# Softmax sums of causal attention: four 32-column products of ones in place of two of 64

**Profiler page.** One profiled execution on the slowest core, in us unless ns is written; L12 is line 12 of the kernel. 1 busy time (PEld: TensorE's weight loads), 2 busy tenths in 40 slices (PEclk: granted clock), 3 DMA queues, 4 the chain that ended last, 5 costly groups with the idle time before them and its releaser, 6 DMA issues.

```text
span 2424.1 us, 32461 instructions; the slowest of 8 cores (2412.7 to 2424.1 us)
## 1 busy us (share of the span) xinstructions
PE 2051.3 (85%) x10578; PEld 872.1 (36%) x10768; DVE 1029.3 (42%) x1617; ACT 1019.4 (42%) x1387; POOL 560.4 (23%) x717
## 2 busy tenths in 40 slices
PE   5898988879657777879999999677778799999995
PEld 3233333223223333334444444333433344444442
DVE  2455555444555665634311221456666343124213
ACT  0666666566734444554211211344546542222122
POOL 3334333231223333210000000133332101000101
PEclk9999999989878987789999999999887899999997
DMA  8031010020352220124444444322210247435942
GB/s 118 10 114 19 10 19 9 36 35 14 103 149 66 66 75 15 21 35 71 81 72 73 78 76 85 113 72 60 75 23 13 36 75 139 79 64 113 167 83 82
DMA packets 51665, 160.23 MB, mean 66 GB/s; under 512 B 7216, under 2 KB 11440, under 8 KB 49968
## 3 DMA queue, kind: packets, MB, share of 16 engines
q0 software_dynamic: 30080, 98.81, 24.5%
q1 hardware_dynamic: 21424, 59.34, 7.6%
HBM read 231.76 MB, written 16.78 MB: 103 GB/s over the span
## 4 chain that ended last, share of the span: by engine, by line
PE 71%; DVE 10%; issue 8%; ACT 6%; DMA 4%; DVEq 0%; POOL 0%; ACTq 0%; POOLq 0%; SPq 0%
PE PS L811 13%; PE PS L798 12%; PE PS L797 11%; PE PS L652 5%; PE PS L594 5%; PE PS L723 4%; PE PS L715 3%; PE PS L630 3%; PE PS L696 2%; PE PS L600 2%; PE PS L768 2%; PE PS L754 2%; DMA POOL<-w1P 2%; PE PS L607 1%; ACT POOL L1250 1%
## 5 line engine op out<-in xcount | busy, mean ns | idle before, releaser
L797 PE MATMUL PS<-HF,POOL 128*128 128x512 bf16 (+1 forms) x1353 | 514.5, 380 | 33.7 <-ACT HF L1334 26.1
L798 PE MATMUL PS<-HF,POOL 128*128 128x512 bf16 (+1 forms) x1408 | 534.6, 380 | 3.6 <-DMA POOL<-w1P 0.7
L1142 DVE SCALAR_TENSOR_TENSOR POOL<-PS,SMALL,POOL 128x512 bf16<-128x512 f32 (+1 forms) x176 | 132.1, 750 | 448.9 <-ACT POOL L1377 448.7
L811 PE MATMUL PS<-POOL 128*128 128x512 bf16 (+1 forms) x1379 | 315.4, 380 | 3.7 <-DMA POOL<-w2P 1.4
L1201 ACT ACTIVATE SQT<-PS,DS 128x1024 bf16<-128x1024 f32 (+1 forms) x231 | 252.0, 1121 | 128.4 <-DVE PS L888 65.6
L1377 ACT ACTIVATE POOL<-PS,SMALL 128x512 f32<-128x512 f32 (+1 forms) x176 | 120.9, 687 | 425.8 <-PE PS L798 425.7
L797 PEld LDWEIGHTS PS<-HF,POOL 128*128 128x128 bf16 (+1 forms) x1408 | 136.9, 97 | 209.6 <-issue 44.9
L888 DVE TENSOR_TENSOR PS<-PS,RS 128x768 f32<-128x768 f32 (+1 forms) x120 | 130.2, 1085 | 175.4 <-PE PS L630 168.8
L811 PEld LDWEIGHTS PS<-POOL 128*128 128x128 bf16 (+1 forms) x1408 | 132.2, 98 | 187.7 <-issue 44.1
L1250 ACT ACTIVATE POOL<-PS,DS 128x1024 bf16<-128x1024 f32 (+2 forms) x176 | 163.7, 939 | 85.2 <-PE PS L768 84.0
L798 PEld LDWEIGHTS PS<-HF,POOL 128*128 128x128 bf16 (+1 forms) x1408 | 137.5, 98 | 165.9 <-issue 1.9
(11 more groups left out here) (151 smaller groups left out, 2648.9 us busy)
## 6 DMA issues: line engine op xcount, KB each, us to landing
POOL<-w1P POOLq DMA_DIRECT2D x88, 512.0 KB, 5.2
POOL<-CSH SPq DMA_DIRECT2D x64, 512.0 KB, 3.7
POOL<-w2P POOLq DMA_DIRECT2D x32, 704.0 KB, 6.4
XT<-xT SPq DMA_DIRECT2D x4, 2048.0 KB, 13.3
x1spill<-XT SPq DMA_DIRECT2D x4, 2048.0 KB, 8.9
XT<-x1spill POOLq DMA_DIRECT2D x16, 512.0 KB, 9.5
outT<-XT SPq DMA_DIRECT2D x8, 1024.0 KB, 5.1
POOL<-wqkvP POOLq DMA_DIRECT2D x24, 256.0 KB, 4.4
```

The source lines that it names most:

```text
L797: e.matmul(a[0:aw], w[:, c, 0, 0:aw], rhs, start=c == 0, stop=c == 7)
L798: mm = e.matmul(g[0:aw], w[:, c, 1, 0:aw], rhs, start=c == 0, stop=c == 7)
L811: mm = e.matmul(y, w[0:kw, kk, :], k.MC[0:kw, kk, 512 * half:512 * half + 512], start=kk == 0, stop=kk == NK - 1)
L1142: e.scalar_tensor_tensor(k.MC[0:aw, kk, 512 * half:512 * half + 512], ffn_bank(k, th, i, 0)[0:aw], lnp(k, l, "b1a")[0:aw, kk:kk + 1], gelu ...
```

**Timings so far.**

| what | number |
|---|---|
| median of 3 runs | 2431.32 us |
| lowest, highest | 2424.33, 2597.69 us |
| the profiled execution's own time | 2425.66 us |
| its span (slowest core; the cores 2412.7 to 2424.1) | 2424.1 us |
| PE busy | 2051.3 us (85%), 10578 matmuls |
| PEld (weight loads, beside the matmuls) | 872.1 us (36%) |
| DVE, ACT, POOL busy | 1029.3 (42%), 1019.4 (42%), 560.4 us (23%) |
| chain that ended last | PE 71%, DVE 10%, issue 8%, ACT 6%, DMA 4% |
| of it on the changed line, L652 | 5% |

**Computes.**

```python
q = (x @ Wq).reshape(b, s, h, hd).transpose(0, 2, 1, 3)   # k, v alike; h = 16, hd = 64
a_k = rel_emb[clip(abs(j - i), 0, 16)]
scores = jnp.einsum('bhqd,bhkd->bhqk', q, k) * a_k
scores = jnp.where(causal, -jnp.inf, scores)
attn = jax.nn.softmax(scores / np.sqrt(hd), axis=-1)
ctx = jnp.einsum('bhqk,bhkd->bhqd', attn, v)
x = layernorm(x + ctx @ Wo + bo)
x = layernorm(x + two_layers(x))    # each: windowed attention, then w2(a * gelu(g))
```

**Modification.** The context products stay as they are. The two sum products of each piece (64 columns of ones, up to 512 queries each) become up to four: one for each head and each half of the 512 queries, with 32 columns of ones and up to 256 queries, which write 32 rows of bank 1 at columns 0 to 255. A half that the piece does not reach gets no product. The ones come from a tile that holds nothing else, no longer from a third part of the values' buffers, so two memsets go. The first transpose covers 256 columns in place of 512, and the scaling's small operation is split in four, which put each half's sums on both blocks of rows of their head.

```diff
--- before.py
+++ after.py
@@ -315,10 +315,9 @@
     return v
 
 
-def value_rows(v, p, c, h, bank):
-
-    lo = 64 if bank else 128 * h
-    return v.V[p // 2 % 2][:, 2 * c + p % 2, lo:lo + 64]
+def value_rows(v, p, c, h):
+
+    return v.V[p // 2 % 2][:, 2 * c + p % 2, 128 * h:128 * h + 64]
 
 
 def both_heads(t, lo, w):
@@ -647,10 +646,17 @@
     pieces = dense_pieces(u)
     for i, (c, lo, hi, col) in enumerate(pieces):
         start, stop = u.first and i == 0, u.last and i == len(pieces) - 1
-        for bank in range(2):
-            for h in range(2):
-                mm = e.matmul(k.bank(2, bank)[64 * h:64 * h + 64, lo:hi], value_rows(v, p, c, h, bank),
-                              a[:, 512 * h + col:512 * h + col + hi - lo], start=start, stop=stop)
+        for h in range(2):
+            e.matmul(k.bank(2, 0)[64 * h:64 * h + 64, lo:hi], value_rows(v, p, c, h),
+                     a[:, 512 * h + col:512 * h + col + hi - lo], start=start, stop=stop)
+        for h in range(2):
+            for half in range(2):
+                q0, q1 = max(lo, 256 * half), min(hi, 256 * half + 256)
+                if q0 < q1:
+                    lo_row = 64 * h + 32 * half
+                    mm = e.matmul(k.bank(2, 1)[lo_row:lo_row + 32, q0 - 256 * half:q1 - 256 * half],
+                                  k.SMB[:, 0, 0:32], a[:, 512 * h + col + q0 - lo:512 * h + col + q1 - lo],
+                                  start=start, stop=stop or (half == 0 and u.qt == 0 and u.kind == "d1"))
     mm.then_inc(*k.s.ctxd.tick(n))
 
 
@@ -837,8 +843,6 @@
     e.memset(k.SMALL[:, 136:137], 1e-5).then_inc(*k.s.init.tick("eps"))
     e.memset(k.XT[:, 0:6, 0:1], 0.0).then_inc(*k.s.init.tick("xtpad"))
     e.memset(k.SMB[:, 0, :], 1.0).then_inc(*k.s.init.tick("ones"))
-    e.memset(v.V[0][:, :, 64:128], 1.0).then_inc(*k.s.init.tick("v0"))
-    e.memset(v.V[1][:, :, 64:128], 1.0).then_inc(*k.s.init.tick("v1"))
     for gr in FIRST[:FIRST.index(Granule("n2q", 0, 0))]:
         if closes(gr):
             vector_take(k, e, v, 0, gr)
@@ -901,8 +905,6 @@
     elif gr.kind == "v":
         j = value_set(p, "v")
         dst = v.V[j % 2][:, 4 * gr.b:4 * gr.b + 4, :].rearrange("p c (g j) -> p c g j", g=3)
-        if j < 2 and gr.b == 0:
-            e.wait_ge(*k.s.init.at(f"v{j}"))
         e.tensor_copy(dst[:, :, 0:3:2, :],
                       src.rearrange("p (c g j) -> p c g j", c=4, g=2)).then_inc(*k.s.taken.tick(n))
     elif gr.kind == "o":
@@ -938,15 +940,27 @@
 
     p, u = n // NU, UNITS[n % NU]
     e.wait_ge(*k.s.ctxd.at(n))
-    e.transpose(v.RT1, k.bank(2, 1)).then_inc(*k.s.ctxt.tick(p, u.qt))
+    e.transpose(v.RT1[:, 0:256], k.bank(2, 1)[:, 0:256]).then_inc(*k.s.ctxt.tick(p, u.qt))
+
+
+def gather_sums(k, e, v):
+
+    sums = v.RT1[:, 0:256].rearrange("p (b i) -> p b i", i=32)[:, :, 0]
+    for h in range(2):
+        for half in range(2):
+            src = sums[64 * h + 32 * half:64 * h + 32 * half + 32]
+            for to in range(2):
+                row = 64 * h + 32 * to
+                e.tensor_scalar(v.rc[row:row + 32, 8 * half:8 * half + 8], src, 1e-30,
+                                None, op0=ALU.max).then_inc(*k.s.dve.tick())
 
 
 def vector_inverse(k, e, v, n):
+
 
     p, u = n // NU, UNITS[n % NU]
     e.wait_ge(*k.s.ctxt.at(p, u.qt))
-    e.tensor_scalar(v.rc, v.RT1.rearrange("p (b i) -> p b i", i=32)[:, :, 0], 1e-30,
-                    None, op0=ALU.max).then_inc(*k.s.dve.tick())
+    gather_sums(k, e, v)
     e.wait_ge(*k.s.dve.latest())
     e.reciprocal(v.rc, v.rc).then_inc(*k.s.dve.tick())
     e.wait_ge(*k.s.dve.latest())
```

**Estimate beforehand.** The prediction took TensorE to bound the causal attention mostly. Columns saved were worth 24 to 26 us, some 27 at the granted clock; three quarters, 20 us, were taken: 2431 - 20 = 2411 us, range 2400 to 2430.

**Outcome.** Run time went up by 1.1%.

The changed kernel took 2454.32 us (median of four runs, 2453.12 to 2455.18), the kernel before beside it 2430.64 us. The ratio is 1.0106, with a 95% interval of 1.0086 to 1.0126: slower by about 26 us, where 20 us less had been forecast. In some executions the cores of one die show a lower granted clock and take some per cent longer, whatever the kernel; the ratios here and the times given for the experiments leave those executions out.

A forecast was written before the change was run, and what follows sets the result against it.

The forecast's parts named there:

- the stage is bound mostly by TensorE: Causal attention, roughly the first 600 us: TensorE fullest, 86 to 89 of 100 us, though not quite alone on the path.
- the four narrow products overlap: Sum products of 32 columns in the attention: all four expected to overlap as products for the two heads already do.
- pricing the products by their columns alone: Attention's sum products: 61,440 columns saved over eight passes, 24 to 26 us at 0.4 ns; more instructions cost nothing visible.
- The strongest way to a slower kernel: Narrow sum products run only two at a time; two added products with weight loads cost some 40 ns each, about 2454 us.
- VectorE would change little: First transpose, 714 ns, halves 32 times; three more small operations each time eat most of that; both mostly off the path.

The follow-up runs named there:

- the kernel with the wide sums: The changed kernel with one scaling operation and sum products on 64 columns of ones, 128 queries each (in d23 256 and 128): 2411.70 us, ratio 0.9921.

**Why the prediction was wrong.**

The change halved the columns that the sum products stream, by giving each 32 columns of the array in place of 64, and the kernel became 26 us slower. The main cause is twofold, and the halves are about equal. TensorE pays about 0.115 us for each step between a product on 64 columns of its array and one on 32, which took back all that the overlap gave and some 15 us more; and VectorE makes eight small operations for each query tile, some of them in front of a multiplication that ScalarE waits for. With TensorE's products changed and the small operation left single the kernel was slower by a ratio of 1.0063 (about 15 us), with VectorE's operations changed and the old products by 1.0059 (about 14 us), with both by 1.0106 (about 26 us). The sum of the parts, 29 us, agrees within their intervals. Both of these kernels have the shorter transpose, and each leaves out part of the sums' way to their rows, so they show time and not a usable result.

- That the stage is bound mostly by TensorE, so that time saved there is time gained, was right. When the sums took half the column time in the shape of the context products, with VectorE's small operation left single (a kernel that leaves out the sums of the first 256 queries of each tile), it took 2411.70 us, a ratio of 0.9921: nearly what had been forecast for the change itself. On the cores that recorded every matmul TensorE was busy about 21 us less there than before (2049 to 2052 against 2069 to 2078 us), not the 26 of the columns, and the kernel took 19 us less; that the forecast and this kernel agree to 1 us is partly luck.
- That the four narrow products overlap was right: four of 256 queries took 0.22 us, the same as two.
- The step that failed was pricing the products by their columns alone (61,440 columns saved, 26 us at about 0.4 ns). The forecast read from the old timeline that 768 columns took 0.10 us less than 1024 and that more instructions cost nothing. Both are true, but all those products had one shape (128 rows by 64 columns of the array), and the forecast carried this over to products of another shape, with the step between the two shapes put at nothing. The same rows held the missing term: 1024 columns at 0.42 ns are 0.43 us, and the next line began after 0.55 us, so a constant of 0.12 us stood there, and it was paid again at each change of shape. A full piece of 512 queries saved 0.107 us of columns and paid 0.115 us; the piece of 384 (unit d1) saved 0.05 and paid 0.115; the two short pieces together (unit d23) saved nothing and paid three times, 0.35 us. As an estimate, 28 x 0.008 + 4 x 0.06 + 4 x 0.345 = 1.8 us a pass, 15 us in eight passes. The Trainium skill, "TensorEngine Tiling (Array Packing)", section Key Properties, says that changing the tiling mode, and not just the tile, drains the engine. The traces agree that a change of shape costs, about 0.115 us, and that a change of tile or bank within one shape costs nothing that shows (0.21 us for 256 columns at half clock, their own time). They also show that the weight loads of the narrow products start only with the step itself, 0.34 us after the loads ahead of them, while loads of one shape follow after 0.03 us.
- The strongest way to a slower kernel was named as products that run only two at a time and two more weight loads, with 2454 us. The number came out, by luck, for the mechanism did not: the four narrow products do run together (0.22 us, as two), and the kernel with as many products and loads, but of one shape, needed 47 us less of TensorE (2029.6 against 2077.1 us).
- That VectorE would change little, since three more small operations would eat most of the half transpose saved and both lie mostly off the path, was the second step that failed, and twice. The loop body runs eight times for each tile, not four, and each run costs 263 ns on average for eight elements in a partition, more than the 226 ns of the whole old operation. VectorE had 47 us more in all, with the 8.6 us saved in the transposes already taken off. "Mostly off the path" judged by its share of 45 to 53%, an average; but these operations come in a row of 1.5 to 2.8 us, followed by the inverse and the second transpose, ahead of the multiplication that the exponential waits for.
- Part of both losses came with a lower clock. Between 60 and 570 us the granted clock was 0.95 on average over the cores before and 0.92 after; with TensorE's part alone it was 0.93, with VectorE's part alone 0.94 (0.94 too in the kernel with the wide sums, which was faster). As an estimate, had TensorE been busy all the time, these 0.03 would be 510 x 0.03 = 15 us; how much of the loss they truly are, no run separates. So the price per step and the kernel's loss, both 15 us, may agree in part by luck; the 42 us of TensorE between the wide and the narrow form are the firmer figure.

With the sums of the two short pieces put behind both context products, this unit fell from 0.79 to 0.56 us and the kernel from 2454.32 to 2448.82 us; this shows the price per change of shape once more, in a kernel that computes the same.

**What to carry to other kernels.**

Price a stretch of matmuls by its columns plus a constant for each change of tile shape, read from the timeline as the start of the next line minus the columns' time (here about 0.115 us, as much as some 270 columns at 0.42 ns). A narrower tile pays only where it saves more column time than its added changes of shape cost, so group products of one shape, and look whether the weight loads of the next stretch still start beside the products ahead of them. Count the runs of a nested loop before calling its operations small, and place short operations on a few partitions by what stands behind them in the queue, not by the engine's share.

**What the runs showed of the hardware.**

- The constant hardly depends on the clock. In the changed kernel, at a granted clock of 0.50:

```profile
506.75 0.64 PE L650 MATMUL PS<-SQT,POOL 128*64 128x512 bf16 x2
507.32 0.40 PE L657 MATMUL PS<-SQT,SMB 128*32 128x256 bf16 x4
507.66 0.61 PE L629 MATMUL PS<-POOL 64*128 64x512 bf16 x2
```

  Two context products of 512 queries took 0.57 us and four narrow ones of 256 took 0.34, against 0.34 and 0.22 at full clock: the columns double, 0.13 to 0.14 us stay, against 0.11 to 0.13 at full clock. The weight loads of 32 columns, too, took 92 ns (at most 102) over the whole attention, at either clock. So at half clock the narrow form was the faster one, 0.91 us for a full piece against 1.00 for the form of the kernel before (530.58 to 531.58, granted clock 0.50).
- VectorE's small operations from SBUF to SBUF had a median of 163 ns and a maximum of 970; in the stretch shown the long ones ended together with GpSimd's operations, and where GpSimd stood idle the eight took 1.51 us in place of 2.79. The Trainium skill, "SBUF — State Buffer", section "SBUF: two separate sides", says that the two engines share one pair of ports as an exclusive lock, held for a whole instruction, which a VectorE operation with one input takes only in a mode that uses both of its ports. The ends agree with that; no run here shows which mode these operations ran in, or took GpSimd's work away.
- A transpose of half the columns (256 for 512, PSUM to SBUF) took 443 ns against 714: 0.27 us less, so it was not halved.
